# Two sparse graph layers over 8192 nodes: edge lanes split by column half, layer-two rows of the left half gathered in three places

**Profile.** How to read it: one execution, slowest core, us unless ns; L and a number is a source line. 1 busy time by engine, 2 the same in 40 slices (tenths; PEclk the granted TensorE clock), 3 DMA queues, 4 the chain that set the end, 5 groups by cost and what they waited for, 6 DMA issues and landing times.

```text
span 1297.2 us, 25993 instructions
## 1 busy us (share of the span) xinstructions
PE 896.3 (69%) x4120; PEld 626.8 (48%) x4120; DVE 904.8 (70%) x5636; ACT 735.8 (57%) x1121; POOL 756.7 (58%) x822
## 2 busy tenths in 40 slices
PE   4657768877877787787778777754666666666656
PEld 3534434444444444454444444523565555555555
DVE  6767678888888778778888877843565555555555
ACT  4778778888888878788888878421111111111110
POOL 4534445555555555555555555636777777777775
PEclk9778777778778877877787777656776777776676
DMA  7979999999999999999999998101222222222222
GB/s 230 322 245 404 409 370 383 390 396 372 393 387 402 367 384 395 367 385 392 388 393 374 391 391 323 41 24 45 63 62 60 60 62 60 60 62 61 61 62 50
DMA packets 68657, 327.13 MB, mean 252 GB/s; under 512 B 14994, under 2 KB 39956, under 8 KB 52244
## 3 DMA queue, kind: packets, MB, share of 16 engines
q1 hardware_dynamic: 48148, 285.69, 56.5%
q0 software_dynamic: 20480, 41.13, 11.5%
HBM read 313.92 MB, written 12.85 MB: 252 GB/s over the span
## 4 chain that ended last, share of the span: by engine, by line
DMA 27%; POOL 19%; PE 17%; issue 17%; DVE 15%; ACT 2%; DVEq 2%; POOLq 1%; ACTq 0%; SPq 0%
DMA wide<-rows,gather_at 12%; POOL wide L790 11%; DMA G<-rows,gather_at 11%; PE bank L980 7%; POOL G L790 5%; PE bank L1035 3%; PE bank L1027 3%; DVE top L1143 2%; DMA rows<-stage 2%; DMA wide<-in_adj 1%; DVE collect L1180 1%; DVE at L1146 1%; ACT summed_half L870 1%; POOL invs L815 1%; POOL rs L807 1%
## 5 line engine op out<-in xcount | busy, mean ns | idle before, releaser
L870 ACT ACTIVATE summed_half<-wide 128x4096 uint8<-128x4096 int32 x128 | 462.0, 3609 | 7.7 <-DMA wide<-in_adj 4.5
L790 POOL DMA_INDIRECT G<-rows,gather_at x320 | 310.3, 970 | 178.4 <-issue 85.7
L790 POOL DMA_INDIRECT wide<-rows,gather_at x320 | 308.6, 964 | 101.3 <-issue 82.6
L980 PE MATMUL bank<-wide,planes 128*128 128x512 fp8e5 x1024 | 339.2, 488 | 0.0
L1063 PE MATMUL bank<-H,spread 128*128 (+1 forms) x640 | 132.8, 380 | 160.0 <-DVE spread L1377 160.0
L980 PEld LDWEIGHTS bank<-wide,planes 128*128 128x128 fp8e5 x1024 | 120.7, 118 | 190.9 <-issue 132.7
L936 ACT ACTIVATE weight<-logit 128x5 f32<-128x5 f32 x64 | 13.3, 208 | 340.7 <-DVE logit L1406 340.7
L1063 PEld LDWEIGHTS bank<-H,spread 128*128 128x128 f32 x640 | 116.0, 275 | 175.2 <-issue 150.8
L1180 DVE TENSOR_SCALAR collect<-lane,edge_row,weight 128x128 f32<-128x128 f32 x640 | 176.3, 352 | 7.1 <-ACT weight L902 1.4
L815 POOL TENSOR_TENSOR invs<-n2s,minus_half 128x2 f32<-128x2 f32 x64 | 60.3, 943 | 159.5 <-DVE n2s L1303 159.4
L1374 DVE COPY gather_at<-edge_node 128x5 uint32 (+1 forms) x64 | 12.7, 200 | 182.6 <-DMA wide<-rows,gather_at 179.1
(11 more groups left out here) (149 smaller groups left out, 1411.4 us busy)
## 6 DMA issues: line engine op xcount, KB each, us to landing
wide<-in_adj SPq DMA_DIRECT2D x128, 2048.0 KB, 8.8
G<-rows,gather_at POOLq DMA_INDIRECT x320
wide<-rows,gather_at POOLq DMA_INDIRECT x320, 2.5
rows<-stage SPq DMA_DIRECT2D x16, 264.0 KB, 4.7
rows<-stage SPq DMA_DIRECT2D x64, 66.0 KB
out_rows<-hp SPq DMA_DIRECT2D x64, 64.0 KB, 2.4
w0x<-in_w SPq DMA_DIRECT2D x1, 64.0 KB, 1.8
wq_sb<-in_wq SPq DMA_DIRECT2D x1, 64.0 KB, 2.1
```

The source lines that it names most:

```text
L790: nc.gpsimd.indirect_dma_start(out=buffer[0:lanes, ph, c, :], out_offset=None, in_=table, in_offset=bass.IndirectOffsetOnAxis(ap=gather_at ...
L870: nc.scalar.activation(summed_half[:, h], wide[:, par, h * HALF:(h + 1) * HALF], ACT.Copy, accum_out=entries[:, t, h:h + 1]).then_inc(halv ...
L980: last = nc.tensor.matmul(words[par], planes[:, k], low_byte[:, par, k * WORDS:(k + 1) * WORDS], start=(k == 0), stop=(k == BITS - 1))
```

**Starting point.**

| | before |
|---|---|
| median of three runs | 1299.1 us |
| the profiled execution, its own time | 1298.98 us |
| its span | 1297.2 us |
| PE busy | 896.3 us (69%) |
| DVE busy | 904.8 us (70%) |
| ACT busy | 735.8 us (57%) |
| POOL busy | 756.7 us (58%) |
| bytes moved by DMA | 327.13 MB, mean 252 GB/s |
| mean granted TensorE clock | 0.751 of full speed |

**Computes.**

```python
h = relu(layernorm(x))
e = leaky_relu((h @ W) @ a[:D] + ((h @ W) @ a[D:]).T)         # 8192 x 8192
x = x + elu(softmax(where(adj > 0, e, -1e12)) @ (h @ W))       # layer one
h = relu(layernorm(x))
Qn, Kn = cos_normalize(h @ Wq.T), cos_normalize(h @ Wk.T)
p = softmax(where(adj > 0, Kn @ Qn.T, -9e15)) @ h
p = p where the row of adj has an entry, else h
return x + 0.5 * p + 0.5 * h                                   # layer two
```

**Modification.** The entries of a node row are split by column: the left half is columns 0 to 4095, the right half the rest. The left entries of a tile take the edge lanes 0 to 319 and the right ones 320 to 639, so chunks 0 and 1 hold left entries only, and read only the first half of `rows1`. Counts, running sums, middles and reaches exist once for each half, and the operations that spread a tile over its lanes work in two parts of 320. The gathers of chunks 0 and 1 from `rows1` are issued for tiles 0 to 19 in the stream's steps 44 to 63, for tiles 20 to 39 in the drain's eight steps, and for tiles 40 to 63 in the last stage's first 24 steps, forty tiles ahead; their rows stay in a buffer of their own (`GL`), which lies where the `adj` buffers and, ahead of them, some scratch tensors were. The last stage gathers three chunks for each tile. The copy of the indices is gone from the last stage, its loops on GpSimd and VectorE are written out, and all chunks are gathered with 128 lanes. The scratch of the halves' sums on ScalarE has one buffer in place of two.

```diff
-LAST = 96
-ROOM = EDGES - P + LAST
+SIDES = 2
+LEFT = CHUNKS // 2
+SIDE = EDGES // SIDES
+MIDDLE = SIDE - LEFT * P
+EARLY = 20
+AHEAD = 20
 LEAST_SUM = 2.0 ** -40
 TINY = 2.0 ** -100
 FIRST = SLOTS
-LANE = SLOTS + 3
-INFO = SLOTS + 4
+LANE = SLOTS + 4
+INFO = SLOTS + 5
...
-        wide = sb("wide", [P, 2, N], I32)
+        room = sb("room", [P, EARLY * LEFT * ROW + 2 * N])
+        wide = room[:, EARLY * LEFT * ROW:].bitcast(I32).rearrange("p (a n) -> p a n", a=2)
+        GL = room[:, 0:T * LEFT * ROW].rearrange("p (t c r) -> p t c r", t=T, c=LEFT)
...
-        count = sb("count", [P, T])
-        total = sb("total", [P, T])
+        count = sb("count", [P, T, 4])
         least = sb("least", [P, T])
-        neg_mid = sb("neg_mid", [P, T])
-        reach = sb("reach", [P, T])
+        neg_mid = sb("neg_mid", [P, T, SIDES])
+        reach = sb("reach", [P, T, SIDES])
...
-        summed_half = sb("summed_half", [P, 2, HALF], U8)
+        summed_half = sb("summed_half", [P, HALF], U8)
...
-        GB = wide[:, 0].bitcast(F32)[:, 0:DEEP * CHUNKS * ROW] \
-            .rearrange("p (b c r) -> p b c r", b=DEEP, c=CHUNKS)
+        GR = room[:, T * LEFT * ROW:(T * LEFT + DEEP * (CHUNKS - LEFT)) * ROW] \
+            .rearrange("p (b c r) -> p b c r", b=DEEP, c=CHUNKS - LEFT)
+
+        def edges_of(t, b, c):
+
+            return GL[:, t, c] if c < LEFT else GR[:, b, c - LEFT]
...
-            def gather(buffer, ph, par, table, chunks, sems):
-                for c in chunks:
-                    lanes = LAST if c == CHUNKS - 1 else P
-                    nc.gpsimd.indirect_dma_start(
-                        out=buffer[0:lanes, ph, c, :], out_offset=None, in_=table,
-                        in_offset=bass.IndirectOffsetOnAxis(ap=gather_at[0:lanes, par, c:c + 1], axis=0)) \
-                        .then_inc(sems[ph], 16)
+            def gather(rows, table, nodes, landed):
+                nc.gpsimd.indirect_dma_start(
+                    out=rows, out_offset=None, in_=table,
+                    in_offset=bass.IndirectOffsetOnAxis(ap=nodes, axis=0)).then_inc(landed, 16)
+
+            def gather_left(t, ph):
+
+                after(pool, l_gathered[ph], (t - ph) * (16 * LEFT // 4))
+                for c in range(LEFT):
+                    gather(GL[:, t, c], rows1[0:N // SIDES + 1, :], edge_node[:, t, c:c + 1], l_gathered[ph])
...
+            first = T - EARLY
+            for s in range(10):
+                step(s, s % 2)
+            pairs(pool, 10, first, step)
+            for par in range(2):
+                pool.wait_ge(stored1[par], 16 * T // 4)
+
+            def step_early(s, ph):
+                step(s, (ph + first) % 2)
+                gather_left(s - first, ph)
+            for s in range(first, T):
+                step_early(s, (s - first) % 4)
+
+            pool.wait_ge(bits_ready, 2 * T)
+            pool.wait_ge(halves_added, 2 * T)
+            done = EARLY
+            for s in range(T, T + LAGS):
+                step(s, s % 2)
+                upto = EARLY + AHEAD * (s - T + 1) // LAGS
+                for t in range(done, upto):
+                    gather_left(t, t % 4)
+                done = upto
             for par in range(2):
                 pool.wait_ge(stored1[par], 16 * T // 2)
-            nc.gpsimd.memset(GB[:, :, CHUNKS - 1, :], 0.0).then_inc(lanes_cleared, 1)
-            pool.wait_ge(lanes_cleared, 1)
             pool.wait_ge(flag_ready, 1)
             with pool.If(pool.value_load(flag[0:1, 0:1]) != 0):
                 general_gpsimd(pool)
             with pool.Else():
                 def step_b(s, ph):
-                    if due(s, 1):
-                        after(pool, b_at, s - 1 + 1)
-                        after(pool, b_sum, s - 5 + 1)
-                        gather(GB, (ph - 1) % DEEP, (ph - 1) % 2, rows1, range(CHUNKS), b_gathered)
-                steps(pool, LAGS_B, step_b, DEEP)
+                    if due(s, 0):
+                        after(pool, b_sum, s - 4 + 1)
+                        for c in range(LEFT, CHUNKS):
+                            gather(GR[:, ph, c - LEFT], rows1, edge_node[:, s, c:c + 1], b_gathered[ph])
+
+                for s in range(T):
+                    step_b(s, s % 4)
+                    if s + EARLY + AHEAD < T:
+                        gather_left(s + EARLY + AHEAD, s % 4)
...
+            def measure(t, par, ready):
+                for h in range(SIDES):
+                    last = nc.scalar.activation(away[:, par, h * SIDE:(h + 1) * SIDE], edge_mid[:], ACT.Abs,
+                                                bias=neg_mid[:, t, h:h + 1])
+                last.then_inc(ready, 1)
...
-                after(act, halves_added, 2 * t + h - 1)
-                nc.scalar.activation(summed_half[:, h], wide[:, par, h * HALF:(h + 1) * HALF], ACT.Copy,
+                after(act, halves_added, 2 * t + h)
+                nc.scalar.activation(summed_half[:], wide[:, par, h * HALF:(h + 1) * HALF], ACT.Copy,
...
-                    nc.scalar.activation(away[:, par], edge_mid[:], ACT.Abs, bias=col(neg_mid, s - 2)) \
-                        .then_inc(away_ready, 1)
+                    measure(s - 2, par, away_ready)
...
-                    nc.tensor.matmul(before[par], tri[:], count_1[:, par:par + 1], start=True, stop=True) \
+                    nc.tensor.matmul(before[par], tri[:], count[:, s - 2, 0:SIDES], start=True, stop=True) \
...
-                                                    GB[:, (ph - 3) % DEEP, c, 0:D + 2],
+                                                    edges_of(s - 3, (ph - 3) % DEEP, c)[:, 0:D + 2],
...
+            def mark_rows(t, par, ready):
+                for h in range(SIDES):
+                    last = nc.vector.tensor_scalar(spread[:, par, h * SIDE:(h + 1) * SIDE],
+                                                   away[:, par, h * SIDE:(h + 1) * SIDE],
+                                                   reach[:, t, h:h + 1], None, ALU.is_le)
+                last.then_inc(ready, 1)
...
-                    mark(nc.vector.tensor_scalar(used[:], info[:, 0:SLOTS], 0.0, None, ALU.is_gt))
+                    mark(nc.vector.tensor_tensor(
+                        used[:], info[:, 0:SLOTS].unsqueeze(1).broadcast_to([P, SIDES, SLOTS]), side_from[:],
+                        ALU.is_gt))
                 used_at = chain.count
                 if due(s, 2):
                     chain.need(used_at)
-                    mark(nc.vector.reduce_sum(col(count, s - 2), used[:], AX.X))
+                    mark(nc.vector.tensor_reduce(count[:, s - 2, 1:4:2], used[:], AX.X, ALU.add))
                 if due(s, 8):
                     after(dve, f_turned, s - 8 + 1)
                     nc.vector.tensor_copy(h2T[:], turned[par]).then_inc(fT_ready, 1)
                 if due(s, 3):
                     after(dve, spread_out, s - 3 + 1)
-                    mark(nc.vector.tensor_tensor(nth[:], edge_no[:], by_edge[odd][:, :, FIRST], ALU.subtract))
+                    mark(nc.vector.tensor_tensor(first_by[:], by_edge[odd][:, :, FIRST:FIRST + SIDES], side[:],
+                                                 ALU.mult))
...
-                    nc.vector.tensor_scalar(count_1[:, par:par + 1], col(count, s - 2), 1.0, None, ALU.max) \
-                        .then_inc(counted, 1)
+                    t = s - 2
+                    nc.vector.scalar_tensor_tensor(count[:, t, 0:1], count[:, t, 3:4], 1.0, count[:, t, 1:2],
+                                                   ALU.max, ALU.subtract).then_inc(counted, 1)
                 if due(s, 3):
-                    mark(nc.vector.tensor_tensor(
-                        pick[:], slot_no[:].unsqueeze(1).broadcast_to([P, CHUNKS, SLOTS]),
-                        nth[:].unsqueeze(2).broadcast_to([P, CHUNKS, SLOTS]), ALU.is_equal))
+                    mark(nc.vector.tensor_reduce(first[:], first_by[:], AX.X, ALU.add))
...
+                if new:
+                    mark(without(1, rest[:, 0]))
+                rest_at = chain.count
+                chain.settle()
...
-                    nc.vector.tensor_scalar(spread[:, par], away[:, par], col(reach, s - 2), None,
-                                            ALU.is_le).then_inc(spread_ready, 1)
+                    mark_rows(s - 2, par, spread_ready)
...
-                MARKS_B = 3
-
                 def step_b(s, ph):
                     par, odd = ph % 2, 1 - ph % 2
-                    if due(s, 0):
-
-                        after(dve, b_gathered[(ph - 2) % DEEP],
-                              (s - 2 - (ph - 2) % DEEP) * (16 * CHUNKS // DEEP) + 16 * CHUNKS
-                              if not isinstance(s, int) or s >= 2 else 0)
-                        nc.vector.tensor_copy(gather_at[:, par], edge_node[:, s, :]).then_inc(b_at, 1)
                     if due(s, 1):
                         after(dve, b_away, s - 1 + 1)
```

(114 more changed lines are left out.)

23 lines of the change are left out of this document (8 added, 15 removed).

**Effect.** Change in run time: -3.1%.

| | before | after |
|---|---|---|
| median | 1299.18 us (4 runs) | 1260.49 us (1256.95 to 1260.61, 4 runs) |
| ratio after / before | | 0.9693, 95% interval 0.9678 to 0.9707 |
| span of the profiled execution | 1297.2 us | 1255.2 us |
| DVE busy | 904.8 us (70%) | 938.3 us (75%) |
| POOL busy | 756.7 us (58%) | 748.7 us (60%) |

The account below looks back on a forecast made before the run. The prediction took GpSimd's issue of gathers to bound the last stage and the DMA engines the stream. Its terms were 1299 - 89 (last stage) + 30 (drain) + 12 (stream) = 1252 us, between 1222 and 1284, faster 0.91.

Parts of the forecast that it names:

- The pace of the last stage: Last stage before the change: GpSimd's issue of gathers sets the pace, five gathers making 6.4 us a tile.
- The pace with three gathers a tile: Last stage, 40 tiles: GpSimd needs 3.8 us, TensorE or VectorE takes over at 4.2 us a tile; stage gains 89 us.
- TensorE's time: Last stage: with its idle left out, a tile costs TensorE about 4.1 us (6.4 less 137/61).
- The drain: Drain: forty gathers bring 51 us of GpSimd work ahead of the small powers, some 30 us idle; 30 us longer.
- The stream: Stream, bound by the DMA engines: early gathers' DMA time and VectorE's settled step and split operations make it 12 us longer.
- forty early gathers: Stream: two gathers fit GpSimd's free time a step, but each takes 0.23 us of all DMA engines, 9 us for forty.
- The sum: Whole kernel: 1299 less 89 for the last stage, plus 30 for the drain and 12 for the stream, 1252 us.
- The strongest way to the other side: Stream +50 from delayed powers, drain takes full 51, last stage gains only 60: about 1340 us; slower had chance 0.07.

**Why the prediction was right, and where a step of it failed.**

The forecast was 1252 us, between 1222 and 1284, and faster; 1260.49 us was measured, with a ratio of 0.9693. The main cause of the gain is the one forecast: GpSimd issues one gather each 1.25 us in the last stage and sets the pace there, and 40 of the 64 tiles now have three gathers in that stage in place of five. The last stage went from 416.6 to 313.3 us. With the column split but all gathers left in the last stage the kernel took 1320.86 us, 1.5% more than before: the rest of the change taken together costs time.

**The pace of the last stage, which the forecast put on GpSimd: right.** Five gathers a tile stayed at 6.3 us (72 gathers in 90 us).

**The pace with three gathers a tile, forecast as 4.2 us and set by TensorE or VectorE: failed, in the favourable direction.** It is 3.75 us, and GpSimd sets it still: it waits for another engine 1.5 us in 130. The term that was mis-sized is TensorE's time, 4.1 us a tile, taken from a stretch in which the granted clock was 0.71, a mix of the two levels. With shorter idle gaps the clock went to 1.00, 2.4 GHz, and the matmul of the spread fell from 392 to 285 ns; TensorE then is busy for 2.7 us a tile and has 1.0 us of idle time. VectorE is busy for 3.6 us a tile, just under the pace. The Trainium skill says that "the default state is throttled, and activity releases the throttle" (TensorE: Matmul & The Clock Gate, "The HAM clock gate"). The trace agrees: the clock is 0.65 between 1000 and 1090 us, where TensorE waits 2.3 us a tile (33.4 / 14.7) for VectorE's spread, and 1.00 between 1110 and 1240 us, where it waits 1.0 us. Forty tiles at 3.75 in place of 4.2 us are 18 us; the last stage gave 103 us in place of 89, 14 us more. The other 4 us were not traced to a place.

**The drain, forecast 30 us longer: right, in size and reason.** It is 29.2 us longer. VectorE waits up to 7.6 us, 0.7 us before the change, for a small power of GpSimd that stands behind the gathers. With the drain's gathers put back into the last stage the kernel took 1277.08 us: that part costs 28 us there and saves 47.

**The stream, forecast 12 us longer: failed.** It is 32.1 us longer. The 12 us were 9 for the DMA time of forty early gathers and 3 for VectorE. The early gathers were near that: the stream's last 20 steps take 246.3 us with the split and no early gathers, and 251.5 and 253.8 us in two kernels that have them, so 5 to 8 us by single traces. The term that the sum put at nothing is what the new lanes cost the DMA engines: the split leaves a middle chunk in which about half of the lanes have no edge and read row 0 of the table, and in the last stage, where it can be read alone, such a gather keeps the DMA engines for 0.44 to 0.47 us where another of the same bytes takes 0.25. The stream is bound by the DMA engines (share 0.96), and in it the gathers took 10.9% of the engines' time where it had been 7.9%, so it pays. When the idle lanes of the middle chunk alone read rows of their own, the gathers' share fell to 7.4%, steps 9 to 63 took 657.2 us in place of 678.1, and the kernel 1237.53 us, a ratio of 0.9508 to the kernel before in place of 0.9693; with all chunks' idle lanes spread it took 1233.32 us, 0.9468. With the fifth chunk's idle lanes alone spread the stream took 679.3 us. What remains of the 32 us, 11 to 13, is about what the forecast had; how it divides between the early gathers and VectorE was not measured apart.

**The sum** came within 8 us by luck, because the two misses stand against each other: 20 us too little for the stream, 14 us too little gain for the last stage.

**The strongest way to the other side (about 1340 us: 50 us for early gathers that hold back the stream, 51 for the drain, only 60 gained in the last stage at the lower clock)** didn't come: the early gathers cost 5 to 8 us, the drain 29, and the clock rose rather than stayed.

What stays open is why idle lanes on row 0 cost so much in the middle chunk and so little in the fifth. In the changed kernel the middle chunk's idle lanes lie in the lower half of the partitions, the fifth's in the upper half. The Trainium skill (DMA: Bandwidth & Descriptors, "The descriptor swizzle") has, for a transfer of 1 MiB to 128 partitions, the DMA engines 0 to 7 write partitions 0 to 63 and the engines 8 to 15 the others. No run here shows the time engine by engine, and no kernel was tried in which the halves change places. The half alone can't be the answer: in the kernel before, the fifth chunk was gathered with 96 lanes, nearly all of them idle and on row 0, in the lower half too, and rows of their own for them left the stream as it was (645.7 us for 645.8) and took the gathers' share only from 7.9 to 7.3%. That kernel took 0.7% less in all, for which the traces show no place. It was not tested either whether it is row 0 that is slow or any row that many lanes read at once.

**What to carry to other kernels.**

Where the engine that issues gathers sets a stage's pace at a fixed price each (here 1.25 us), look for gathers whose inputs are complete earlier, and price each place by what waits there: in the stream an early gather cost 0.13 to 0.19 us (5 to 8 us for forty, by single traces), in the drain 0.7 us (28 us for forty), in the last stage 1.25 us. Take an engine's time per tile at the clock that the new pace will grant, not at the one of the old pace, before it is named as the next limit. And when a layout changes, count the idle lanes and look at what they read: here the gather that was half idle cost more than a full one of the same bytes, and rows of their own for the idle lanes took the ratio to the kernel before from 0.9693 to 0.9468.

**What the runs showed of the hardware that was not expected.**

Gathers of 128 rows and 68 KB held the DMA engines for 0.25 us or for 0.47 us; the slow ones, one in three, were gone when the idle lanes of one chunk got other indices. With half of the middle chunk's lanes on one and the same row the software queue's packets took 15.0% of the engines' span, with these lanes spread over the table 12.5%, in the same number of packets and bytes (20480, 43.29 MB). With only the fifth chunk's idle lanes left on row 0, two gathers in a row of the last stage took 0.28 and 0.23 us. Nearly all of 96 lanes on that row, in the kernel before, cost the stream nothing that its time shows. TensorE's granted clock went from 0.65 to 1.00 within one stage when its wait a tile fell from 2.3 to 1.0 us, and a float32 matmul of 128 columns from 392 to 285 ns.
